# Swapping the operands of an expert layer's first matmul, with the hidden tile transposed afterwards

## What was changed

The first layer swaps its operands: the tokens `eT` become stationary, and the expert's weights are the moving operand, 512 columns at a time, read at the register's address. The hidden tile then comes out with tokens on the partitions. ScalarE and VectorE copy it to `hs`, half each; TensorE transposes its eight blocks of 128 x 128 (`turn_hidden`) into two PSUM banks, 3 and 4, unused in this stage before; ReLU with the bias reads those. The copy of the weights into `first` and its buffer are gone. The order on TensorE becomes: transposes of hidden tile k, `up` of k+1, first half of `down` of k, token transposes of k+2, second half of `down` of k. `gat` now lies where `ys` lay, and its clearing waits for one packing step fewer.

```diff
@@ -322,10 +322,12 @@
 
         weights, d0 = carve(0, [E, DC * F + FC * D])
         eT, d0 = carve(d0, [UNROLL, DC, P])
+        hs, d0 = carve(d0, [F])
         hT, d0 = carve(d0, [FC, P])
         yo, d0 = carve(d0, [UNROLL, 2 * D])
-        gat, d0 = carve(d0, [UNROLL, PK])
-        first, d0 = carve(d0, [UNROLL, DC * F])
+        assert d0 <= gat_at
+        gat, d0 = carve(gat_at, [UNROLL, PK])
+        assert d0 <= pks_at
 
         wqkv, _ = carve(pks_at, [3, DC, D])
 
@@ -411,7 +413,8 @@
         gat_in = [sem(f"gat_in{u}") for u in range(UNROLL)]
         et_ready, et_sb = sem("et_ready"), sem("et_sb")
         h_ready = sem("h_ready")
-        first_s = sem("first_s")
+        h_act, h_dve = sem("h_act"), sem("h_dve")
+        ht_ready = sem("ht_ready")
         ht_act, ht_dve = sem("ht_act"), sem("ht_dve")
         ye_ready = sem("ye_ready")
         alph_s = sem("alph_s")
@@ -459,9 +462,6 @@
                     body(it * UNROLL + u, u, it)
             for u in range(UNROLL):
                 body(TILES - UNROLL + u, u, TILES // UNROLL - 1)
-
-        w_cols = weights.rearrange("p e f -> p (e f)")
-        EACH = DC * F + FC * D
 
         def y_rows(j):
 
@@ -843,7 +843,7 @@
             deviations(CH - 1)
             second_norm(CH - 1)
             pool.wait_ge(aff_ready, CH)
-            pool.wait_ge(pk_s, CH)
+            pool.wait_ge(pk_s, CH - 1)
             pool.memset(gat[:, :, :], 0.0).then_inc(gat_clear, 1)
 
             def gather(k):
@@ -1029,32 +1029,25 @@
             def expert_of(k):
                 return act.value_load(tile_tab[0:1, bass.ds(k, 1)], min_val=0, max_val=E - 1)
 
-            def hidden(k, e):
+            def hidden(k):
+
                 act.wait_ge(h_ready, 2 * k + 1)
-                for b in range(4):
-                    last = act.activation(hT[:, b], ps[:, 1, b * P:(b + 1) * P], ACT.Relu,
-                                          bias=tabT[:, bass.ds(e * FC + b, 1)])
-                last.then_inc(ht_act, 1)
-
-            def lay_first(k, u):
-
-                e = expert_of(k)
-                wait_apart(act, w_ready, e + 1)
-                act.copy(first[:, u], w_cols[:, bass.ds(e * EACH, DC * F)]).then_inc(first_s, 1)
+                act.copy(hs[:, 0:HALF], ps[:, 1, :]).then_inc(h_act, 1)
 
             def tile(k, u, it):
-                left = TILES - 1 - k if isinstance(k, int) else TILES
                 e = expert_of(k)
 
                 act.wait_ge(gat_in[u], 16 * it + 16)
                 act.activation(alph[:, u, 0:1], gat[:, u, 2 * D:2 * D + 1], ACT.Exp, scale=-1.0).then_inc(alph_s, 1)
-                hidden(k, e)
-                if left >= 2:
-                    lay_first(k + 2, (u + 2) % UNROLL)
-
-            act.wait_ge(packed_done, 1)
-            lay_first(0, 0)
-            lay_first(1, 1)
+                act.wait_ge(ht_ready, 2 * k + 1)
+                for c in range(4):
+                    last = act.activation(hT[:, c], ps[:, 3, c * P:(c + 1) * P], ACT.Relu,
+                                          bias=tabT[:, bass.ds(e * FC + c, 1)])
+                last.then_inc(ht_act, 1)
+                if not (isinstance(k, int) and k == TILES - 1):
+                    hidden(k + 1)
+
+            hidden(0)
             tiles_of(act, tile)
 
 
@@ -1308,19 +1301,22 @@
                                              tabT[:, bass.ds(e * DC + (E * (FC + DC) + c), 1)], ALU.mult, ALU.add)
                 last.then_inc(et_sb, 1)
 
-            def hidden(k, e):
+            def hidden(k):
                 dve.wait_ge(h_ready, 2 * k + 2)
-                for b in range(4, FC):
-                    last = dve.tensor_scalar(hT[:, b], ps[:, 2, (b - 4) * P:(b - 3) * P],
-                                             tabT[:, bass.ds(e * FC + b, 1)], 0.0, ALU.add, ALU.max)
-                last.then_inc(ht_dve, 1)
+                dve.tensor_copy(hs[:, HALF:], ps[:, 2, :]).then_inc(h_dve, 1)
 
             def tile(k, u, it):
                 left = TILES - 1 - k if isinstance(k, int) else TILES
                 e = expert_of(k)
-                hidden(k, e)
+                dve.wait_ge(ht_ready, 2 * k + 2)
+                for c in range(4, FC):
+                    last = dve.tensor_scalar(hT[:, c], ps[:, 4, (c - 4) * P:(c - 3) * P],
+                                             tabT[:, bass.ds(e * FC + c, 1)], 0.0, ALU.add, ALU.max)
+                last.then_inc(ht_dve, 1)
                 if left >= 1:
-                    scale_shift(k + 1, (u + 1) % UNROLL)
+                    hidden(k + 1)
+                if left >= 2:
+                    scale_shift(k + 2, (u + 2) % UNROLL)
 
                 dve.wait_ge(alph_s, k + 1)
                 dve.tensor_scalar(alph[:, u, 1:2], alph[:, u, 0:1], 1.0, None, ALU.add).then_inc(y_chain, 1)
@@ -1335,6 +1331,8 @@
                                          in1=gat[:, u, D:2 * D], op0=ALU.mult, op1=ALU.add).then_inc(yo_s, 1)
 
             scale_shift(0, 0)
+            hidden(0)
+            scale_shift(1, 1)
             tiles_of(dve, tile)
 
 
@@ -1695,35 +1693,50 @@
                     mm = transpose(ps[:, 0, c * P:(c + 1) * P], gat[:, u, c * P:(c + 1) * P])
                 mm.then_inc(et_ready, 1)
 
+            w_cols = weights.rearrange("p e f -> p (e f)")
+            EACH = DC * F + FC * D
+
             def up(k, u):
-
-                pe.wait_ge(first_s, k + 1)
+                e = expert_of(k)
+                wait_apart(pe, w_ready, e + 1)
                 pe.wait_ge(et_sb, k + 1)
-                for b in range(FC):
+                for half in range(2):
                     for c in range(DC):
-                        mm = pe.matmul(ps[:, 1 + b // 4, b % 4 * P:(b % 4 + 1) * P],
-                                       first[:, u, c * F + b * P:c * F + (b + 1) * P], eT[:, u, c],
+                        mm = pe.matmul(ps[:, 1 + half, :], eT[:, u, c],
+                                       w_cols[:, bass.ds(e * EACH + (c * F + half * HALF), HALF)],
                                        start=(c == 0), stop=(c == DC - 1))
-                    if b % 4 == 3:
-                        mm.then_inc(h_ready, 1)
-
-            def down(k, u, e):
+                    mm.then_inc(h_ready, 1)
+
+            def turn_hidden(k):
+                for half, s in ((0, h_act), (1, h_dve)):
+                    pe.wait_ge(s, k + 1)
+                    for c in range(4):
+                        at = half * HALF + c * P
+                        mm = transpose(ps[:, 3 + half, c * P:(c + 1) * P], hs[:, at:at + P])
+                    mm.then_inc(ht_ready, 1)
+
+            def down(k, u, left, it):
+                e = expert_of(k)
                 for half, s in ((0, ht_act), (1, ht_dve)):
                     pe.wait_ge(s, k + 1)
-                    for b in range(4 * half, 4 * half + 4):
-                        mm = pe.matmul(ps[:, 5 + u, 0:D], hT[:, b], w_cols[:, bass.ds(e * EACH + (DC * F + b * D), D)],
-                                       start=(b == 0), stop=(b == FC - 1))
+                    for c in range(4 * half, 4 * half + 4):
+                        mm = pe.matmul(ps[:, 5 + u, 0:D], hT[:, c], w_cols[:, bass.ds(e * EACH + (DC * F + c * D), D)],
+                                       start=(c == 0), stop=(c == FC - 1))
+                    if half == 0 and left >= 2:
+
+                        turn_tokens(k + 2, (u + 2) % UNROLL, it + 1 if u == 0 else it + 2)
                 mm.then_inc(ye_ready, 1)
 
             def tile(k, u, it):
                 left = TILES - 1 - k if isinstance(k, int) else TILES
-                e = expert_of(k)
-                up(k, u)
+                turn_hidden(k)
                 if left >= 1:
-                    turn_tokens(k + 1, (u + 1) % UNROLL, it + 2 if u == UNROLL - 1 else it + 1)
-                down(k, u, e)
+                    up(k + 1, (u + 1) % UNROLL)
+                down(k, u, left, it)
 
             turn_tokens(0, 0, 1)
+            up(0, 0)
+            turn_tokens(1, 1, 1)
             tiles_of(pe, tile)
```

## The program it belongs to

```python
B, S, D, F, E = (8, 256, 256, 1024, 8)
x = input_features.reshape(-1, D)
aff = x @ centroids.T
eid = jnp.argmax(aff, axis=-1)
alpha = sigmoid(sum(x * centroids[eid], axis=-1))
xn = (x - mu) * rsqrt(var + EPS)
xln = xn * ln_g[eid] + ln_b[eid]
for e in range(E):
    h = relu(xln @ w1[e] + b1[e])
    ffn = ffn + onehot[:, e:e + 1] * (h @ w2[e] + b2[e])
out = x + alpha * ffn
```

## Baseline

| what | us |
| --- | --- |
| median of 3 runs (lowest to highest) | 987.65 (986.62 to 988.37) |
| profiled execution, its own time | 987.65 |
| its span in the profile | 985.9 |
| TensorE busy over the span | 917.6 (93%) |
| VectorE, ScalarE, GpSimd busy | 646.7, 516.7, 446.6 |
| first layer L1704, 1248 records, busy | 148.1 |
| second layer L1714, 624 records, busy | 141.2 |
| copy of the first-layer weights L1043, 39 times, busy | 74.0 |
| gather of a tile's tokens, issue to landing, median | 3.4 |

### One profiled run, no edit

The page is one execution under the profiler, slowest core; times in us unless marked ns, Lnnn a source line. Parts: engine busy times, 40 slices in busy tenths (PEclk is TensorE's granted clock), DMA queues, the critical chain, the costliest instruction groups (busy, mean ns, idle before and its releaser), DMA issues.

```text
span 985.9 us, 19306 instructions
## 1 busy us (share of the span) xinstructions
PE 917.6 (93%) x6105; PEld 554.3 (56%) x6106; DVE 646.7 (66%) x2086; ACT 516.7 (52%) x869; POOL 446.6 (45%) x755
## 2 busy tenths in 40 slices
PE   5999899999999999999999999963999999999996
PEld 3665333333343444433444434443999999999995
DVE  4667988888888788788888887155344434444342
ACT  2444166676756666667567566824334344343440
POOL 4544223322248676666685776851123222232321
PEclk9999779999999999999999999985899999999998
DMA  6784654235640753456427505754811111111100
GB/s 222 183 249 148 130 67 56 42 37 67 88 63 25 111 67 61 77 62 88 84 28 131 67 23 130 279 150 107 295 46 59 44 40 60 47 52 37 43 26 1
DMA packets 68012, 88.54 MB, mean 90 GB/s; under 512 B 9899, under 2 KB 52254, under 8 KB 67746
## 3 DMA queue, kind: packets, MB, share of 16 engines
q1 hardware_dynamic: 62948, 75.04, 36.7%
q0 software_dynamic: 4992, 12.61, 4.2%
HBM read 63.88 MB, written 26.10 MB: 91 GB/s over the span
## 4 chain that ended last, share of the span: by engine, by line
PE 81%; DVE 12%; DMA 2%; issue 2%; ACT 1%; POOL 1%; POOLq 0%; DVEq 0%; SPq 0%; ACTq 0%
PE ps L1704 14%; PE ps L1714 14%; PE ps L1471 13%; PE ps L1399 13%; PE ps L1452 10%; PE ps L1411 6%; DVE ps L1098 5%; PE ps L1344 4%; PE ps L1428 3%; DVE mx L1101 3%; PE ps L1512 2%; DMA arena<-in_L_attn_x_dram 1%; DVE st L1166 1%; DVE arena L1160 1%; DVE mx L1098 1%
## 5 line engine op out<-in xcount | busy, mean ns | idle before, releaser
L979 ACT ACTIVATE arena<-ps 128x1024 f32<-128x1024 f32 (+3 forms) x384 | 296.0, 813 | 127.0 <-PE ps L1452 125.2
L1098 DVE CUSTOM_DVE_ANT_0 ps<-ps,maskF 128x512 f32<-128x512 f32 (+3 forms) x512 | 240.4, 514 | 40.5 <-PE ps L1399 36.8
L1399 PE MATMUL ps<-arena 99*128 99x512 bf16 (+3 forms) x768 | 233.9, 339 | 19.5 <-DVE mx L1098 11.1
L1399 PEld LDWEIGHTS ps<-arena 99*128 99x128 bf16 x768 | 73.6, 97 | 211.6 <-DVE mx L1098 87.8
L1452 PE MATMUL ps<-arena 102*128 102x512 bf16 (+3 forms) x768 | 190.3, 329 | 0.9 <-DVE mx L1098 0.7
L1101 DVE TENSOR_REDUCE mx<-ps 128x1 f32<-128x512 f32 x256 | 164.5, 685 | 27.9 <-PE ps L1399 26.0
L1471 PE MATMUL ps<-arena 128*32 128x512 f32 (+3 forms) x1536 | 163.8, 498 | 0.0
L788 POOL TENSOR_SCALAR_AFFINE_SELECT arena<-arena 128x512 f32<-128x512 f32 x128 | 81.5, 637 | 152.3 <-ACT arena L979 151.4
L1704 PEld LDWEIGHTS ps<-arena 128*128 128x128 f32 x1248 | 147.8, 195 | 3.5 <-issue 1.6
L1704 PE MATMUL ps<-arena 128*128 128x128 f32 x1248 | 148.1, 278 | 1.2 <-DVE arena L1306 1.2
L1714 PE MATMUL ps<-arena 128*128 x624 | 141.2, 379 | 0.0
(11 more groups left out here) (154 smaller groups left out, 872.8 us busy)
## 6 DMA issues: line engine op xcount, KB each, us to landing
arena<-qk_parts SPq DMA_DIRECT2D x192, 128.0 KB
arena<-in_L_ffn_w_dram SPq DMA_DIRECT2D x16, 1024.0 KB, 11.3
qk_parts<-arena SPq DMA_DIRECT2D x32, 384.0 KB, 2.5
packed_tokens<-arena SPq DMA_DIRECT2D x8, 1026.0 KB, 7.8
arena<-in_L_attn_x_dram SPq DMA_DIRECT2D x16, 512.0 KB, 5.5
arena<-mrows SPq DMA_DIRECT2D x96, 4.0 KB, 1.8
b2r<-in_L_ffn_b_dram SPq DMA_DIRECT2D x1, 1024.0 KB
arena<-packed_tokens,ids POOLq DMA_INDIRECT x39, 3.4
```

Source lines behind the costliest of these rows:

```text
L979: act.activation(probs[s % 3][:, 2 * p:2 * p + 2, c:], ps[:, 2 * p:2 * p + 2, c:], ACT.Exp).then_inc(exp_s, 1)
L1098: dve.tensor_tensor_reduce(src, src, maskF[:, HALF - w:], 1.0, LOW, ALU.add, ALU.max, dst).then_inc(max_s, 1)
L1399: pe.matmul(ps[:, score_bank(n, s, h), 0:chunk_cols(s)], q_aug[u][0:KS, t // 4, h, (t % 4) * P:(t % 4 + 1) * P], k_aug[u][0:KS, h, c * HAL ...
```

## Forecast, written ahead of the run

TensorE was taken to bound the expert stage: 0.88 us of transposes less 0.13 us in the first layer, net +0.75 us a tile, +29 us over 39 tiles, with the ends +31 us; 1019 us, range 1013 to 1027.

## Timing with the edit

Slower: a run takes 3.0% more time than it did.

The changed kernel takes 1017.35 us (median; 1016.99 to 1017.71), against 987.61 us before in the same comparison: ratio 1.0302, 95% interval 1.0284 to 1.0320, so 29.7 us slower. Predicted were 1019 us, range 1013 to 1027.

The account below looks back on a forecast made before the run.

Parts of the forecast that it names:

- only TensorE's work counts: Expert stage: TensorE sets the pace without a gap, so ScalarE's weight copy (1.90 us a tile) was never waited for.
- Price of a transpose: TensorE, expert stage: eight new hidden-tile transposes at 0.11 us each add 0.88 us a tile.
- The shorter first layer: First layer on TensorE: same columns in 8 records of 512 take about 3.44 us, 0.13 us less a tile.
- The sum: Expert stage: net +0.75 us a tile, times 39 is +29 us; together with the ends +31 us.
- the ends of the stage: Filling and draining the turned order exposes about 1 us at the start (copy, scale and shift), 1 us at the end (ReLU).
- the new order hides the evictions: Expert stage: the turned order of work hides the new evictions behind other matmuls, except when filling and draining.
- The new loop: Output, gather, transpose two tiles ahead: gather lands 5.3 us after the second layer, transpose due about 6.1 us; no wait expected.
- The way to the other side: First layer at 512 columns far faster than its column count, hiding transposes: 6.9 us a tile, 974 us; chance of faster 0.03.

## Review

### Why the prediction was right

**The main cause.** Eight f32 transposes of 128 x 128 a tile went onto an engine that had no idle time. They take 0.87 us of a tile of 7.98 us in the changed kernel. Added alone to the kernel before, with nothing else changed, eight such transposes cost 34.2 us (1022.11 against 987.87 us), against 29.7 us for the whole change. The difference is mainly the first layer, which became 0.13 us a tile cheaper (5.1 us in 39 tiles).

**That only TensorE's work counts** was right. The prediction counted TensorE's work alone, as this engine had no gap. It was busy 60.00 of 60 us before and after, at a granted clock of 1.00. The weight copy of 1.90 us a tile left ScalarE, whose busy time fell from 25.18 to 14.43 us in 60 us, and TensorE had no wait that this could have shortened. A changed kernel that keeps the copy was not run.

**Price of a transpose.** It was taken from the two token transposes that the kernel already had (0.22 us, so 0.11 us each), not from the mean of one record, 273 ns, as neighbouring records overlap. Eight took 0.87 us; 0.88 us was forecast.

**The shorter first layer.** 3.44 us was forecast for the same columns in streams of 512, as the second layer took 3.46 us for as many in streams of 256; 3.44 us was measured against 3.57 us before. With the swapped roles kept but the streams cut back to 128 columns it took 3.57 us again, and the kernel 1024.06 us. The Trainium skill (page "TensorE: Matmul & The Clock Gate", section "Wait — 56ns, not 53.3ns?") gives a fixed cost of about 2.5 ns per matmul at full clock. Per record, the traces have 0.02 us / 8 = 2.5 ns from 16 to 8 records, which fits, though 0.02 us is hardly more than the rounding; from 32 to 16 they have 0.11 us / 16 = 7 ns, more than that.

**The sum.** Net +0.75 us a tile was forecast; 7.99 - 7.25 us was measured, 0.746 us, 29.1 us over 39 tiles. For the ends of the stage, where the new order has no other tile's matmuls to hide the copies and the ReLU behind, 2 us were forecast, 1 us at each end; in the profile the stage is 30.6 us longer, which leaves about 1.5 us. The chains split this up. At the start, the ten transposes between the first layer of the first tile and that of the second take 1.79 us (697.42 to 699.21) with the waits for VectorE among them, instead of 1.09 us in a row: 0.7 us. At the end, TensorE sits idle 0.99 us for the last ReLU, and the second layer behind it takes 3.73 instead of 3.46 us: 1.25 us together. Against this stand 0.4 us that the prediction had no term for: the first layer of the first tile ran partly at the lower clock in both kernels, and took 5.65 - 3.44 = 2.2 us more than a later one after the change, 6.22 - 3.57 = 2.65 us more before it (mean granted clock over it 0.65 and 0.59). That was luck: with nothing changed but the wait for the gather, which was left out, the same layer took 6.52 us. So the sum of the ends came out near the forecast, their parts less so.

**That the new order hides the evictions** (the copies of the hidden tile out of PSUM and the ReLU, beside other tiles' matmuls) was right, and it matters. With the same operands and transposes, but TensorE's steps in the order of before (first layer, token transposes, hidden transposes and second layer, each waiting for what the step before it leads to), a tile took 9.25 us and the kernel 1064.38 us.

**The new loop** (output, gather, token transposes two tiles ahead) was forecast not to wait, with 0.8 us to spare: the tokens land 5.3 us after the second layer, and their transposes are due at 6.1 us. No wait was right; the spare time was sized too large. With six of the eight hidden transposes left out, the tile is short enough for the loop to set the pace: there the transposes started 5.45 us after the second layer, and one turn of the loop took 7.52 us (7.39 to 7.60 us in the chain), against the changed kernel's tile of 7.98 us. So about 0.5 us are spare. Taking the wait for the gather out of the changed kernel left its stage about as long as it was (316.43 and 315.70 us), but with six of the eight hidden transposes left out as well it shortened the stage by 5.4 us (297.27 to 291.91 us).

**The way to the other side**, transposes hidden behind a much faster first layer, did not come about: its 4096 columns a tile (8 records of 512) took 3.44 us, hardly less than the 3.57 us of before, and all eight transposes stand in the chain with their full 0.87 us.

### What to carry to other kernels

Where one engine is busy without a gap, a change is priced by that engine's own added and removed work, taken from the chain of the kernel as it is: spacing in a row, not the mean duration of a record. Here swapping a matmul's operands spared copies on an engine that had time to spare, and the result had to be turned back on the one that had none; the turning cost 0.87 us a tile and the longer streams gave back 0.13 us. After lengthening or shortening a tile, look at the loops that run through a transfer (output, gather, next use): here one that is about 0.5 us shorter than the tile cost nothing, and became the bound when the tile was made 0.65 us shorter.

### What the runs showed of the hardware

- An f32 transpose of 128 columns takes 0.109 us in a row, one record; an f32 matmul of 128 columns takes 3.57 / 16 = 0.223 us, two records. That is a factor of 2, both at a granted clock of 1.00. The Trainium skill (page "TensorE: Matmul & The Clock Gate", section "Terms") has the transpose mode 4 times faster for FP32; these traces show 2 against an f32 matmul of the same shape.
- Right behind a wait, 16 second-layer records took 3.72 us instead of 3.46 us, at a granted clock of 1.00; it did so in the tiles of the kernel with TensorE's steps in the order of before, and at the end of the changed kernel (3.73 us). A first layer behind a wait took 3.69 instead of 3.44 us, and two token transposes 0.44 instead of 0.22 us. So a wait of TensorE cost 0.22 to 0.27 us beyond itself here; the cause stays open.
- As many columns cost 3.57, 3.46 and 3.44 us in 32, 16 and 8 records (the 16 are the second layer's): most of the gain comes with the first doubling. In the kernel before, the weight loads of both layers were busy 56.62 of 60 us, which may be why the shortest streams pay more; that was not tried.
